# Casting the high half a whole tile at a time in a two-layer graph kernel

### What does this kernel compute?

```python
h = features @ neigh_W.T
deg = adj.sum(axis=1, keepdims=True) + 1.0
h = adj @ h / deg
z = jnp.concatenate([features, h], axis=-1) @ lin_W.T
x = _layernorm(x + z)                                   # first layer
agg = relu((adj @ x) @ W_agg)
x = _layernorm(x + (s * agg + (1.0 - s) * x))           # second layer, s = sigmoid(w)[:, None]
```

### What does the change do?

The piece that is cast at a time becomes four chunks, a whole tile, and the high buffers become two of a tile each; the memory stays the same. `ACT_STEPS` is numbered in pieces, so its keys are halved: a step now comes behind a whole cast, where before it came behind the first half cast of the same tile.

```diff
-PIECE_CHUNKS = 2
+PIECE_CHUNKS = 4
 PIECE_COLS = PIECE_CHUNKS * BLOCK
 TILE_PIECES = TILE_CHUNKS // PIECE_CHUNKS
-HI_BUFS = 4
+HI_BUFS = 2
 LO_BUFS = 2
...
-ACT_STEPS = {4: "copy sums", 6: "copy partial", 8: "part", 14: "std", 18: "x1 hi"}
+ACT_STEPS = {2: "copy sums", 3: "copy partial", 4: "part", 7: "std", 9: "x1 hi"}
```

### Where does the old version spend its time?

One profiled execution on the slowest core, in us unless ns is written; L12 is line 12 of the kernel. 1 busy time (PEld: TensorE's weight loads), 2 busy tenths in 40 slices (PEclk: granted clock), 3 DMA queues, 4 the chain that ended last, 5 costly groups with the idle time before them and its releaser, 6 DMA issues.

```text
span 1487.9 us, 18732 instructions
## 1 busy us (share of the span) xinstructions
PE 1454.1 (98%) x6466; PEld 1196.8 (80%) x6466; DVE 1121.0 (75%) x1127; ACT 918.8 (62%) x1051; POOL 17.3 (1%) x39
## 2 busy tenths in 40 slices
PE   8999999999999999999999999999999999999997
PEld 6778888888888888888888888888788888877875
DVE  6888897687575665747476574749888999899998
ACT  5777676566464554636455463647777777766774
POOL 0000000000000000000000000000000000000000
PEclk9999999999999999999999999999999999999999
DMA  5799998797785766758586676769999999999992
GB/s 234 306 353 363 361 346 304 292 356 261 261 332 204 295 249 264 283 210 314 199 305 239 257 281 231 301 257 420 368 377 381 380 379 380 382 363 377 371 369 99
DMA packets 66390, 457.69 MB, mean 308 GB/s; under 512 B 7712, under 2 KB 8096, under 8 KB 12064
## 3 DMA queue, kind: packets, MB, share of 16 engines
q1 hardware_dynamic: 63936, 449.11, 79.1%
q0 software_dynamic: 2400, 7.87, 1.3%
HBM read 448.82 MB, written 8.13 MB: 307 GB/s over the span
## 4 chain that ended last, share of the span: by engine, by line
PE 88%; DVE 5%; ACT 3%; DMA 3%; issue 2%; SPq 0%; ACTq 0%; DVEq 0%
PE acc L577 23%; PE acc L569 22%; PE acc L571 22%; PE acc_partial L571 6%; PE acc_partial L577 6%; PE acc_partial L569 6%; DVE adj_lo L481 4%; DMA ring<-adj_tiles 2%; ACT adj_hi L366 2%; PE h_ps L510 1%; PE turned L532 1%; DVE y L436 1%; PE turned L530 0%; DVE stats L442 0%; ACT part L344 0%
## 5 line engine op out<-in xcount | busy, mean ns | idle before, releaser
L481 DVE TENSOR_TENSOR adj_lo<-ring,adj_hi 128x2048 fp32r<-128x2048 f32 x340 | 772.9, 2287 | 327.9 <-PE acc_partial L577 267.6
L366 ACT CAST adj_hi<-ring 128x1024 fp32r<-128x1024 f32 x680 | 697.5, 1051 | 481.2 <-PE acc_partial L571 278.8
L569 PE MATMUL acc<-adj_hi,h 128*128 128x512 f32 x1024 | 400.2, 391 | 1.8 <-ACT adj_hi L366 1.8
L571 PE MATMUL acc<-adj_hi,h 128*128 128x512 f32 x1024 | 398.7, 389 | 0.0
L577 PE MATMUL acc<-adj_lo,h 128*128 128x512 f32 x1024 | 275.4, 391 | 3.3 <-DVE adj_lo L481 3.3
L569 PE MATMUL acc<-adj_hi,x_hi 128*128 128x512 f32 x656 | 256.8, 391 | 0.0
L571 PE MATMUL acc<-adj_hi,x_lo 128*128 128x512 f32 x656 | 255.4, 389 | 0.0
L577 PEld LDWEIGHTS acc<-adj_lo,h 128*128 128x128 f32 x1024 | 190.7, 188 | 47.1 <-DVE adj_lo L481 8.3
L569 PEld LDWEIGHTS acc<-adj_hi,h 128*128 128x128 f32 x1024 | 192.3, 188 | 42.1 <-issue 2.3
L571 PEld LDWEIGHTS acc<-adj_hi,h 128*128 128x128 f32 x1024 | 192.3, 188 | 39.7
L366 ACT CAST adj_hi<-late_ring 128x1024 fp32r<-128x1024 f32 x160 | 160.8, 1051 | 58.5 <-PE acc L571 29.2
(11 more groups left out here) (60 smaller groups left out, 404.8 us busy)
## 6 DMA issues: line engine op xcount, KB each, us to landing
ring<-adj_tiles SPq DMA_DIRECT2D x340, 1024.0 KB, 5.5
late_ring<-adj_tiles SPq DMA_DIRECT2D x80, 1024.0 KB, 7.3
x_cols<-xT SPq DMA_DIRECT2D x4, 1024.0 KB, 8.8
partials<-stage POOLq DMA_DIRECT2D x15, 256.0 KB, 5.9
partial_in<-partials SPq DMA_DIRECT2D x15, 256.0 KB, 7.3
out<-stage POOLq DMA_DIRECT2D x15, 256.0 KB, 5.8
out<-stage SPq DMA_DIRECT2D x1, 256.0 KB, 2.0
setup<-lin_WT SPq DMA_DIRECT2D x1, 128.0 KB, 2.3
```

What stands on the lines that cost most here:

```text
L366: nc.scalar.copy(adj_hi[:, buffer_of(layer, b, shared, j, HI_BUFS, TILE_PIECES), :], memory[:, half * PIECE_COLS:(half + 1) * PIECE_COLS]) ...
L481: nc.vector.tensor_tensor(adj_lo[:, buffer_of(layer, b, shared, t, LO_BUFS), :], slot_of(layer, b, shared, t)[1], adj_hi[:, hi_at:hi_at + ...
L569: nc.tensor.matmul(bank_[:, :], feat_hi[:, chunk + k, :], hi, start=(first and half + k == 0), stop=False)
L571: done = nc.tensor.matmul(bank_[:, :], feat_lo[:, chunk + k, :], hi, start=False, stop=False)
```

### What were the times without the change?

| what | value |
|---|---|
| median of 3 runs (lowest to highest) | 1490.99 us (1488.02 to 1491.44) |
| the profiled execution | its span is 1487.9 us; no separate time is recorded for it |
| TensorE matmul busy | 1454.1 us (98%) |
| VectorE busy | 1121.0 us (75%) |
| ScalarE busy | 918.8 us (62%) |
| 680 + 160 half casts of 128 x 1024 | 697.5 + 160.8 us, 1051 ns each |
| 340 + 80 subtractions of 128 x 2048 | 772.9 + 181.6 us, about 2287 ns each |
| moved by DMA | 457.69 MB, mean 308 GB/s |

### What was expected?

TensorE was taken to set the pace in the second adjacency pass. Sixteen blocks times 0.25 us gave 4.0 us, counted as 3.5, with little change in the first pass: 1487.5 us, range 1481 to 1497.

### Did it help?

The kernel needs nearly the same time, 0.37% more.

The changed kernel takes 1495.58 us (median of 5 runs, 1494.49 to 1497.82), beside 1490.84 us for the kernel before (5 runs, 1488.02 to 1491.44). The ratio on record is 1.0037, with a 95% interval of 1.0024 to 1.0049: slower by less than half a per cent, which is small but clear of the noise, and by 4.7 us in the medians. The two profiled executions lie 7.3 us apart (spans of 1495.2 and 1487.9 us); the kernel before scatters by 3.4 us over its runs, and its profile is of a short one, that of the changed kernel of a long one (1496.8 us).

The account below looks back on a forecast made before the run.

Parts of the forecast that it names:

- The second-layer term of the sum: Second adjacency pass: tile 4's subtraction starts 0.25 us earlier in sixteen blocks, 4.0 us, of which 3.5 us is counted.
- In the first pass little changes: its later blocks have no wait at all.: First adjacency pass: little change expected, since its later blocks show no wait; no time entered in the sum.
- That eats slack but is no wait: before, the low half was ready about 1.6 us early.: Steady stretch, second pass: cast starts about 0.9 us later, subtraction shifts with it, only slack is lost.
- The rival that I named: "y" and "normalise" steps make a new 0.5 us wait in each of about 16 blocks: 1499 us; slower given 0.15.
- The relu between the half casts held back VectorE in the second layer: Second pass, tile 4: four relus between half casts delay VectorE; moved behind, subtraction starts 0.25 us earlier per block.
- The duration of the whole cast: ScalarE's cast of a whole tile: estimated at 1.80 to 2.00 us, from the pair's 2.00 and an extrapolated 1.80.

### Why was the prediction wrong?

I forecast 1487.5 us, a gain of 3.5 us, and the kernel took 1495.58 us. The measured time lies at the slow end of my range of 1481 to 1497 us, but the sign was wrong. The second-layer term of the sum held: 3.5 us forecast, 3.4 us less in the trace. The first layer, which I had put at nothing, lost 11.0 us there from the third block's turning on, about three times that.

**The main cause.** Two whole-tile buffers let a cast start only when TensorE has read all of the tile two back, about 0.9 us (four matmuls) later than with four half-tile buffers. In the first layer the low half of tile 5 (the value minus its cast, which VectorE makes and TensorE multiplies last) comes behind 2.0 us of side work of VectorE: the "y" step (scale and add, 1.12 us) and the statistics (0.87 us). It was made only 0.11 to 0.16 us before TensorE's matmuls took it, and TensorE's weight load already waited 0.17 us for it, so nothing was to spare. In the changed kernel it is made 0.83 us later at one such tile (0.77 in the late blocks), and all of it is lost: TensorE waits 0.52 to 0.58 us in the wait rows and 0.78 us on the mean in the block's period. That is 10.2 us in thirteen periods and 0.8 us in the next. With the later release put alone into the kernel before, each late first-layer block took 0.92 us more, and the kernel 1518.74 us beside 1490.98. With the change kept and the four statistics operations of first-layer blocks, and the side steps behind them, moved two tiles on, the wait was gone (65.76 us a late block, 65.83 before, 66.60 changed) and the kernel took 1484.39 us.

**The step that failed: "In the first pass little changes: its later blocks have no wait at all."** I read the absence of a wait in the matmul rows as slack, and so put this term at nothing; it measured 11.0 us. The margin had to be read from the end of the subtraction (307.86 us) and the start of the matmuls that take it (308.01 us), and from the weight-load rows, which did show a wait in the kernel before: 0.17 us at this tile, 0.19 to 0.20 us in the late blocks. I also left out that the tiles whose product is taken twice come last in a first-layer block, so tiles 4 and 5 go by at the same 2.72 us as in the second layer, with a y step and statistics of the same length (2.0 us) between their subtractions.

**"That eats slack but is no wait: before, the low half was ready about 1.6 us early."** That describes a steady tile (1.8 us to the matmuls in the trace, 1.6 us to their weight load). It doesn't hold at tile 5, where the y step and the statistics had already taken all of it. The rival that I named, a new wait of some 0.5 us in about 16 blocks, was the right mechanism. It stands beside the sum of the second layer, with 1499 us and in a band (slower) to which I gave a chance of 0.15. The wait came under the side steps of the first layer, in 15 blocks: 14 waits in that layer and one in the first block of the next.

**The relu between the half casts held back VectorE in the second layer: right.** I had put the gain at 0.25 us a block, 4.0 us in sixteen blocks, and counted 3.5 us. The relu stands between half casts in fifteen blocks, not sixteen, since the last block is finished behind the loop. Fifteen periods got shorter by 3.4 us together, 0.22 us each on the mean and 0.28 us late in the layer. The reading behind it held too: from the start of the tile's last high matmul to the start of the subtraction it was 2.66 us before and is 2.38 us now, 0.28 us less. What I didn't price is that this gain is the rest of two opposed terms, the cast that starts four matmuls later and the relu that is no longer inside it. With ScalarE's steps moved behind the second half cast and the early release kept, a late block took 22.80 us in place of 23.85 and the kernel 1472.73 us, a ratio of 0.9875. So the placement alone is worth about 1.05 us a late block, and the whole-tile release gives most of that back (alone it cost 0.91 us a late block).

**The duration of the whole cast: inside my bounds of 1.80 to 2.00 us.** It is 1.92 us. The Trainium skill, on the page ScalarE: Activation LUTs, section What ACT_TABLE_LOAD costs, gives an activation with immediate scale and bias as 186 ns and 0.833 ns for each column, and says that two in a row overlap by about 93 ns. The kernel's casts are copies; taken as such activations, an estimate by that section for 2048 columns is 1892 ns, and the trace has 1915 ns, and for 1024 columns it is 1039 ns, and the trace has 1051. The pair took 2.00 us, 0.10 us less than twice 1.05 us, so the overlap agrees too. My lower bound of 1.80 us had a wrong working: a straight line through 0.29 us at 128 columns and 0.95 us at 1024 gives 1.70 us at 2048, not 1.80. It also took its lower point from a relu with other operands (it reads `turned` and a scale for each partition).

**The first-layer y step also crosses into the second layer.** The period in which the second layer's first block finishes the first layer's last grew by 0.80 us, for the same reason: with the statistics moved on it was back at 44.02 us (44.09 before). It belongs to the loss, though it lies behind the layer's end.

What isn't settled: the spans of the two profiled executions differ by 7.3 us and the medians by 4.7 us. In the two traces the periods behind the third turning make 7.6 us (11.0 longer and 3.4 shorter), nearly what the spans differ by; the opening I left out. There even traces of the same first-layer program differ: the turning of the second block starts at 140.79 us in the kernel before and at 138.66 us in the kernel that takes whole tiles in the second layer only. I didn't look for the reason.

### What carries over to other kernels?

Before a buffer is made coarser, find in each stage the tile with the least time between "made" and "used", above all behind the longest side step, and set the later release against that margin; a stage whose matmuls show no wait can stand right at the edge of one in every block, and the rows of the weight loads can show it. Where a change joins two effects (here where side steps stand, and when buffers come free), cost them apart: the placement alone gained 18 us, and together with the coarser release it lost 5 us. In this kernel a side operation that VectorE doesn't need at once belonged behind the cast that VectorE waits for, not between its halves.

### What did the runs show of the hardware that I had not expected?

The idle time printed before a matmul is shorter than what its stream lost. The matmul records last 0.39 us though the next one starts 0.23 us on, so a gap is printed 0.16 us too short and gaps below that aren't printed at all. In a late second-layer block of the kernel before, the low matmuls of tiles 4 and 5:

```profile
1324.63 1.07 PE L577 MATMUL acc<-adj_lo,x_hi 128*128 128x512 f32 x4
...
1328.35 1.20 PE L577 MATMUL acc<-adj_lo,x_hi 128*128 128x512 f32 x4 [0.84 <-DVE adj_lo L481]
```

The row shows a wait of 0.84 us while the starts stand 3.72 us apart and not 2.72, a loss of 1.00 us. With the release made later by itself, a loss of 0.24 us at tile 4 of a late block was printed as no wait. The Trainium skill, on the page Perfetto Trace Analysis, section Tensor Engine Instruction (MATMUL, LD_WEIGHTS), says that the profiler estimates a matmul's end and doesn't observe it; the records here agree with that so far, since they overlap by 0.16 us. The spacing of starts is the safer measure, and by it the moved steps had to be worth 15 us, not 12, in fifteen blocks.

A low half that TensorE waits for is taken 0.05 to 0.06 us after it is made, at tile 5 of every block with a wait there from the second turning on, before and after the change. A distance of 0.11 to 0.16 us between made and taken is therefore not all margin.
